# Attention of a fused decoder layer: turned scores exponentiated out of PSUM, values per batch in four column tiles

### Which function is being tuned?

```python
B, T, D, H, M, F, NP, R = 4, 512, 128, 16, 77, 512, 32, 64
x = layernorm(x + recurrence(x))                       # conv, gates, associative scan, gelu branch
q = heads(x @ Wq + bq); k, v = heads(ctx @ Wk + bk), heads(ctx @ Wv + bv)   # 16 heads of 8
attn = clip(einsum('bhqd,bhkd->bhqk', q, k) * 8 ** -0.5, -1e4, 1e4)
attn = softmax(attn, axis=-1)
x = layernorm(x + einsum('bhqk,bhkd->bqhd', attn, v).reshape(B, T, D) @ Wo + bo)
W1 = einsum('k,kir,kro->io', softmax(l1), A1, B1)      # (128, 512), a sum over 32 * 64 = 2048 rows
W2 = einsum('k,kir,kro->io', softmax(l2), A2, B2)      # (512, 128)
out = layernorm(x + gelu(x @ W1) @ W2)
```

### What does the change do?

- Scores: four matmuls of 308 columns per tile, each in a bank of its own (banks 0 to 3), shifted by half. The shifted scores have three buffers instead of two.
- ScalarE caps both halves, as relu(-z). TensorE turns the capped scores, not the probabilities, into a ring of two PSUM banks, four 128 x 128 pieces to a bank; ScalarE's exponential reads them there and writes the turned probabilities to SBUF, which takes the place of the copies.
- Values: once per batch of 512 tokens instead of per tile. Twelve matmuls, three for each group of four heads, with 32 stationary columns and 512 moving ones, write the four 32-partition quarters of a bank (the four column tiles). The sums come from a second set of twelve, against an indicator in place of the column of ones. Sums are turned to token-major, inverted, spread over 8 channels, turned back and multiplied with the weighted values.
- Second layer norm, projection and their turns go by batch. The last batch's values, projection and norm run among the feed-forward matmuls.
- W2 is summed transposed, in 16 matmuls with 512 columns, and turned with four transposes; it now starts behind W1's copy. The q stack of batch 0, the gate products and the weighting of B2 are reordered.

```diff
-VC = HD + 1
+GC = D // NG
+GT = 3
+CH = 4
+NZ = 3
...
+        vhat = sb("vhat", [P, B, 2, 2, GT, GC])
+        z = ab[:, 0:NZ * 2 * PADW].rearrange("p (s c) -> p s c", s=NZ)
+        at = NZ * 2 * PADW
+        PW = 2 * RT * T
+        pT0 = ab[:, at:at + PW].rearrange("p (i t) -> p i t", t=T)
+        dT = ab[:, at + PW:at + PW + T]
+        oT = ab[:, at + PW + T:at + PW + 2 * T]
+        pT1 = a2f[:, 0:PW].rearrange("p (i t) -> p i t", t=T)
+        onT = a2f[:, PW:PW + T]
...
+        w2t = a2f[:, PW + 2 * T:PW + 3 * T]
+        rx = a2f[:, PW + 3 * T:PW + 4 * T]
+        pT = [pT0, pT1]
...
             def compose_w2(lo, hi):
-                for n in range(lo, hi):
-                    j, k = divmod(n, KT)
-                    if n == 0:
-                        pe.wait_ge(s_y, B)
+                for k in range(lo, hi):
+                    if k == 0:
+                        pe.wait_ge(s_w1, 1)
                         pe.wait_ge(s_b2w, 1)
-                    if n == W2_LATE:
-                        pe.wait_ge(s_z, NT)
-                    if j == 0 and k % (KT // 2) == 0:
+                    if k % (KT // 2) == 0:
                         pe.wait_ge(ld["a2a" if k == 0 else "a2b"], 16)
-                    o = FB[:, j * D:(j + 1) * D] if n < W2_LATE else bank[2][:, 0:D]
-                    last = mm(o, a2[:, k, j * P:(j + 1) * P], b2s[:, k],
-                              start=(k == 0), stop=(k == KT - 1))
-                    if n + 1 in (W2_LATE, FT * KT):
+                    last = mm(MB, b2s[:, k], a2[:, k], start=(k == 0), stop=(k == KT - 1))
+                    if k == KT - 1:
                         last.then_inc(s_w2ps, 1)
+            def turn_w2():
+                pe.wait_ge(s_w2t, 1)
+                for j in range(FT):
+                    last = nc.tensor.transpose(MB[:, j * P:(j + 1) * P], w2t[:, j * P:(j + 1) * P], idn[:])
+                last.then_inc(s_w2ps, 1)
...
             def scores(t):
                 b = t // TPB
-                if t == 0:
-                    pe.wait_ge(s_q0h, NG)
-                    pe.wait_ge(s_q0l, NG)
-                elif t % TPB == 0:
+                if t % TPB == 0 and t > 0:
                     pe.wait_ge(s_qs[b % 2], 16 * 4 * NG * (2 if b == 3 else 1))
                 if t % TPB == 0:
                     pe.wait_ge(s_ks, b + 1)
-                if t >= 1:
-                    pe.wait_ge(s_z, t)
-                for g in range(NG):
-                    lo = g * QUAD
-                    while lo < (g + 1) * QUAD:
-                        hi = min((g + 1) * QUAD, (lo // 512 + 1) * 512)
-                        last = mm(SC[:, lo:hi], qs[:, b % 2, g, (t % TPB) * P:(t % TPB + 1) * P],
-                                  ks[:, b, g, lo - g * QUAD:hi - g * QUAD], start=True, stop=True)
-                        lo = hi
-                last.then_inc(s_sps, 1)
...
+                    for g in (2 * half, 2 * half + 1):
+                        if t == 0:
+                            pe.wait_ge(s_q0h, g + 1)
+                            pe.wait_ge(s_q0l, g + 1)
+                        last = mm(bank[g][:, 0:QUAD], qs[:, b % 2, g, (t % TPB) * P:(t % TPB + 1) * P], ks[:, b, g],
+                                  start=True, stop=True)
+                    last.then_inc(s_sps, 1)
...
-            def weigh_values(t, f):
-                pe.wait_ge(s_pt, 2 * t + f + 1)
-                if t == 0 and f == 0:
-                    pe.wait_ge(s_x1t, B)
-                    pe.wait_ge(s_ones, 1)
-                if t % TPB == 0 and f == 0:
-                    pe.wait_ge(s_vhat, t // TPB + 1)
-                if t >= 1 and f == 0:
-                    pe.wait_ge(s_ots, t)
-                for i in range(RT):
-                    last = mm(AT[:, f * P:(f + 1) * P], vhat[:, t // TPB, f, i].rearrange("p h c -> p (h c)"),
-                              ptb[:, f, i * P:(i + 1) * P], start=(i == 0), stop=(i == RT - 1))
-                last.then_inc(s_ot, 1)
...
+            def turn_scores(t):
+                for c in range(3 if t % 2 else 2):
+                    pe.wait_ge(s_c1 if c else s_c0, t + 1)
+                    o = ring_bank(("piece", chunk_of(t, c)))
+                    if c < 2:
+                        tiles = [(t, CH * c + i) for i in range(CH)]
+                    else:
+                        tiles = [(u, 2 * CH + i) for i in range(2) for u in (t - 1, t)]
+                    for n, (u, i) in enumerate(tiles):
+                        last = nc.tensor.transpose(o[:, n * P:(n + 1) * P], z[:, u % NZ, i * P:(i + 1) * P], idn[:])
+                    last.then_inc(s_ptps, 1)
+            def key_tile(g, j):
+                return g // 2 * RT + g % 2 * (RT - GT) + j
+            def sum_probs(b, lo, hi):
+                if lo == 0:
+                    pe.wait_ge(s_pt, 10 * (b + 1))
+                    if b == 0:
+                        pe.wait_ge(s_ql, B - 1)
+                    else:
+                        pe.wait_ge(s_dt, b)
+                for j in range(lo, hi):
+                    for g in range(NG):
+                        last = mm(DB[g * GC:(g + 1) * GC], ind[:, g % 2, j], pT[b % 2][:, key_tile(g, j)],
+                                  start=(j == 0), stop=(j == GT - 1))
+                if hi == GT:
+                    last.then_inc(s_den, 1)
+            def weigh_values(b, lo, hi):
+                if lo == 0:
+                    pe.wait_ge(s_vhat, b + 1)
+                    if b == 0:
+                        pe.wait_ge(s_w2, 1)
+                    else:
+                        pe.wait_ge(s_ots, b)
+                for j in range(lo, hi):
+                    for g in range(NG):
+                        last = mm(MB[g * GC:(g + 1) * GC], vhat[:, b, g // 2, g % 2, j], pT[b % 2][:, key_tile(g, j)],
+                                  start=(j == 0), stop=(j == GT - 1))
+                if hi == GT:
+                    last.then_inc(s_o, 1)
+            def turn_sums(b):
+                pe.wait_ge(s_dt, b + 1)
+                o = ring_bank(("sums", b))
+                for i in range(TPB):
+                    last = nc.tensor.transpose(o[:, i * P:(i + 1) * P], dT[:, i * P:(i + 1) * P], idn[:])
+                last.then_inc(s_dnps, 1)
+            def turn_inverse(b):
+                pe.wait_ge(s_rx, b + 1)
+                o = ring_bank(("inverse", b))
+                for i in range(TPB):
+                    last = nc.tensor.transpose(o[:, i * P:(i + 1) * P], rx[:, i * P:(i + 1) * P], idn[:])
+                last.then_inc(s_rtps, 1)
...
+            for i in range(1, NT + 1):
+                turn_scores(i - 1)
+                if i < 4:
+                    compose_w2(9 + 3 * (i - 1), min(9 + 3 * i, KT))
+                if i == 4:
+                    turn_w2()
+                b, j = divmod(i - 4, 4)
+                if j == 0 and b >= 1:
+                    project(b - 1)
+                if i < NT:
+                    if j == 0 and b >= 0:
+                        sum_probs(b, 0, 2)
+                    if j == 1 and b >= 0:
+                        sum_probs(b, 2, 3)
+                        weigh_values(b, 0, 1)
+                    if j == 2 and b >= 0:
+                        turn_sums(b)
+                    if j == 2 and b >= 1:
+                        turn_ln2(b - 1)
+                    if j == 2 and b >= 0:
+                        weigh_values(b, 1, 3)
+                    if j == 3 and b >= 0:
+                        turn_inverse(b)
+                if i + 1 < NT:
+                    scores(i + 1)
...
             ffn_hidden(0, 0)
-            turn_back(NT - 1)
-            compose_w2(58, FT * KT)
-            turn_attention(NT - 1)
-            turn_ln2(NT - 3)
-            project(NT - 1)
+            sum_probs(3, 0, GT)
             ffn_hidden(0, 1)
-            turn_ln2(NT - 2)
             ffn_hidden(0, 2)
+            weigh_values(3, 0, GT)
+            turn_sums(3)
             ffn_hidden(0, 3)
-            turn_ln2(NT - 1)
-            for b in range(1, B + 1):
-                if b < B:
-                    for j in range(FT):
-                        ffn_hidden(b, j)
-                for u in range(NU // B * (b - 1), NU // B * b):
-                    ffn_out(u)
+            ffn_hidden(1, 0)
+            turn_ln2(2)
+            turn_inverse(3)
+            ffn_hidden(1, 1)
+            ffn_hidden(1, 2)
+            project(3)
+            ffn_hidden(1, 3)
+            ffn_out(0)
+            ffn_out(1)
+            for j in range(FT):
+                ffn_hidden(2, j)
+            ffn_out(2)
+            turn_ln2(3)
+            ffn_out(3)
+            for j in range(FT):
+                ffn_hidden(3, j)
+            for u in range(4, NU):
+                ffn_out(u)
...
             def cap(t):
-                act.wait_ge(s_z, t + 1)
-                z = zb[t % 2][:, HALF:2 * HALF]
-                fn(z, z, ACT.Relu, scale=-1.0).then_inc(s_zn, 1)
-            def probs(t, f):
```

(221 more changed lines are left out.)

391 lines of the change are left out of this document (133 added, 258 removed).

### What did one profiled run look like?

The page is one execution under the profiler, slowest core; times in us unless marked ns, Lnnn a source line. Parts: engine busy times, 40 slices in busy tenths (PEclk is TensorE's granted clock), DMA queues, the critical chain, the costliest instruction groups (busy, mean ns, idle before and its releaser), DMA issues.

```text
span 179.1 us, 3294 instructions
## 1 busy us (share of the span) xinstructions
PE 163.3 (91%) x1088; PEld 129.8 (72%) x1088; DVE 131.4 (73%) x287; ACT 121.8 (68%) x236; POOL 75.2 (42%) x141
## 2 busy tenths in 40 slices
PE   0999949999986999999999999999999999999970
PEld 0345315445757889799999999999999863866870
DVE  0589997989549869999999999999982230327393
ACT  2689999910581889778888888888888477152200
POOL 0006389548993799932222222222222240213051
PEclk9999996999999999999999999999999999999998
DMA  4999999910341034343003420000000000010123
GB/s 99 239 326 436 401 448 417 428 68 5 106 134 53 2 92 103 86 103 87 5 13 69 101 60 4 0 0 4 0 4 0 0 2 4 0 31 29 33 59 88
DMA packets 8001, 18.53 MB, mean 103 GB/s; under 512 B 1857, under 2 KB 4289, under 8 KB 7216
## 3 DMA queue, kind: packets, MB, share of 16 engines
q1 hardware_dynamic: 7984, 18.32, 31.0%
HBM read 12.81 MB, written 1.05 MB: 77 GB/s over the span
## 4 chain that ended last, share of the span: by engine, by line
PE 60%; DVE 20%; ACT 7%; POOL 5%; issue 3%; DMA 2%; SPq 1%; POOLq 0%; DVEq 0%
PE ps L483 18%; PE ps L470 8%; DVE x L850 7%; PE ps L380 7%; PE ps L456 6%; PE ps L587 6%; PE ps L605 5%; PE ps L397 3%; POOL rs L1111 2%; PE ps L516 2%; DMA lg<-in_logits 2%; DVE kst L870 2%; ACT x1p L692 2%; DVE mx L921 2%; ACT qs L703 1%
## 5 line engine op out<-in xcount | busy, mean ns | idle before, releaser
L483 PE MATMUL ps<-b1s,vhat 128*72 128x128 f32 x320 | 40.2, 273 | 0.0
L483 PEld LDWEIGHTS ps<-b1s,vhat 128*72 128x72 f32 x320 | 35.4, 143 | 0.0
L1110 POOL TENSOR_SCALAR ve<-mv 128x1 f32<-128x1 f32 (+1 forms) x20 | 4.2, 210 | 52.4 <-DVE mv L974 48.5
L921 DVE TENSOR_REDUCE mx<-ps 128x16 f32<-128x1232 f32 x16 | 23.0, 1438 | 1.5 <-PE ps L456 0.4
L730 ACT COPY b1s<-ps 128x640 f32<-128x640 f32 x32 | 22.0, 688 | 1.5 <-PE ps L470 1.3
L470 PE MATMUL ps<-idn,b1s 128*128 128x128 f32 x160 | 22.8, 273 | 0.1
L470 PEld LDWEIGHTS ps<-idn,b1s 128*128 128x128 f32 x160 | 17.5, 141 | 0.6 <-issue 0.5
L397 PEld LDWEIGHTS ps<-b2s,a 128*128 128x128 f32 x128 | 15.9, 192 | 2.4 <-issue 2.4
L456 PE MATMUL ps<-ks,qs 128*128 128x308 f32 (+2 forms) x96 | 15.4, 296 | 1.9 <-issue 1.9
L397 PE MATMUL ps<-b2s,a 128*128 128x128 f32 x128 | 16.9, 275 | 0.0
L794 ACT ACTIVATE b1s<-ps 128x512 f32<-128x512 f32 x16 | 9.3, 600 | 10.4 <-PE ps L587 10.4
(11 more groups left out here) (116 smaller groups left out, 333.5 us busy)
## 6 DMA issues: line engine op xcount, KB each, us to landing
b1s<-in_b SPq DMA_DIRECT2D x2, 2048.0 KB, 16.4
a<-in_a2T SPq DMA_DIRECT2D x2, 2048.0 KB, 25.9
qs<-gx SPq DMA_DIRECT2D x24, 64.0 KB, 2.0
qs<-uu SPq DMA_DIRECT2D x24, 64.0 KB, 2.0
xc<-in_xT SPq DMA_DIRECT2D x4, 256.0 KB, 5.5
a<-in_a1T SPq DMA_DIRECT2D x1, 1024.0 KB, 9.8
b2s<-in_b SPq DMA_DIRECT2D x1, 1024.0 KB, 15.5
out<-a SPq DMA_DIRECT2D x8, 128.0 KB, 1.8
```

What stands on the lines that cost most here:

```text
L483: last = mm(AT[:, f * P:(f + 1) * P], vhat[:, t // TPB, f, i].rearrange("p h c -> p (h c)"), ptb[:, f, i * P:(i + 1) * P], start=(i == 0), ...
L921: v.tensor_reduce(mx[:], SC.rearrange("p (h m) -> p h m", m=M), AX_X, ALU.max).then_inc(s_top, 1)
```

### How long did it take before?

| | us |
|---|---|
| time, median of 3 runs | 181.14 (181.05 to 181.65) |
| the profiled execution's own time | 180.93 |
| its span in the profile | 179.1 |
| TensorE (PE) matmul busy | 163.3 (91%) |
| TensorE weight load (PEld) busy | 129.8 (72%) |
| VectorE (DVE) busy | 131.4 (73%) |
| ScalarE (ACT) busy | 121.8 (68%) |
| GpSimd (POOL) busy | 75.2 (42%) |

### What happened to the run time?

New time over old: 1.103, so slower.

The changed kernel takes 202.44 us (198.85 to 204.75), before 181.39 us beside it: the ratio is 1.103 (95% interval 1.088 to 1.117), slower by about 10%. The profiled span is 202.1 us; before, it was 179.1 us in an execution of 180.93.

A forecast was written before the change was run, and what follows sets the result against it. TensorE alone was taken to bound the kernel from 75 us on. From 181 us, values and sums add 11.6, scores save 3, turning W2 adds 0.4, q stack and third buffer save 3: 187 us, range 171 to 193.

The forecast's parts named there:

- The step on the column tiles: Values and sums on TensorE: only neighbouring tiles' records overlap, so a batch costs 11.6 us, adding 11.6 us in all.
- TensorE still bounds the loop: From 75 us on, TensorE alone forms the chain of waits, 4.56 us per token tile, with VectorE and ScalarE close behind.
- The rival of the forecast: Values and sums: four tiles stream together, 5.2 us per batch; VectorE and ScalarE stop at about 173 us; faster given 0.38.
- The second cap stays off the chain: Per token tile: ScalarE's added second cap does not lengthen the chain of waits while TensorE is slower; no time charged.
- Four score matmuls in place of six save 3 us: Scores on TensorE: fewer matmuls save about 0.2 us for each of 16 tiles, about 3 us.
- The earlier q stack and third buffer return 3 us: Reordered q stack and third score buffer: together they may save 3 us.
- the sum: Whole kernel: 181 + 11.6 - 3 + 0.4 - 3 = 187 us, the 0.4 us being for turning W2.

### Why was the prediction wrong?

The forecast was 187 us, slower, with a range of 171 to 193. It was slower, but at 202.4 us and for another reason, so that the direction came out right by luck.

- **The main cause.** TensorE did not get more work, as forecast, but less (busy 158.2 against 163.3 us); what grew is its idle time, from 15.8 to 43.9 us of the span. Of 23 us lost in the profiled executions, 12.0 lie between the maxima of tiles 0 and 4 and 6.6 between those of tiles 4 and 15. In the first stretch VectorE's clip of 16 values stood 6.4 us while GpSimd ran without a break, and TensorE's next instruction waited 10.0 us behind it. Making GpSimd wait for that one clip cut the stretch from 34.7 to 26.1 us. The long stand is not in every execution: in a run with only the second norm moved to a later tile, in which GpSimd was not made to wait, the clip took 0.73 us and the stretch 29.0, so the stand is worth 5.7 to 8.6 us. With gates for the later clips too, and TensorE issuing the scores of tiles 1 and 2 earlier, the stretch was 22.2 us, no longer than before the change (22.7). In the second stretch ScalarE's caps of both halves, now on the way from VectorE to TensorE, cost 4.5 us: with them left out it took 52.2 instead of 56.7 us (50.1 before, with caps too, so not all of the 4.5 us need be the change's).
- **The step on the column tiles failed.** It was taken that the two records of a matmul must follow each other and that so two tiles at most overlap, by which a batch's sums and values cost 11.6 us. In the last batch, where each set runs in one go, they cost 2 x 2.71 = 5.4 us: the records run in fours. Against 8.7 us before this saves TensorE 3.3 us per batch, about 13 us in all, where 11.6 us more were forecast. The Trainium skill, "TensorEngine Tiling (Array Packing)", section "Theoretical Speedup", gives up to four times; the trace agrees (10.3 / 2.71 = 3.8). The Trainium skill, "TensorE: Matmul & The Clock Gate", section "The mechanism", has matmuls start in strict order. Whether they did is neither shown nor refuted here: four records at a time only say that the two records of a matmul need not follow each other at once.
- **"TensorE still bounds the loop" failed with it.** Freed of 13 us, it idled 12 of 66 us there. The rival of the forecast, 173 us with all four tiles together, also missed: it let VectorE and ScalarE be the next limit by their busy time, but they are busy 48.2 and 44.9 of those 66 us. The chain of waits there goes from one engine to the other almost at every step; that this chain is the limit is a reading of it, borne out in part by the run without caps.
- **"The second cap stays off the chain" failed.** ScalarE's caps stand in the chain of waits, and both together cost the 4.5 us above; the second one alone was not tried.
- **"Four score matmuls in place of six save 3 us" was too much.** Between the maxima of tiles 4 and 15 TensorE was busy 0.85 us a tile with them instead of 0.96, which makes about 1.7 us over 16 tiles, on an engine that has time to spare.
- **"The earlier q stack and third buffer return 3 us" failed.** The first maxima came 3.1 us later (59.3 against 56.3 us). VectorE was late twice, and both times beside GpSimd work that the change had moved there: its convolution took 14.2 us instead of 12.5, with two of the gate products on GpSimd beside it where GpSimd had stood idle, and its first product of the recurrence stood 3.3 us instead of 1.8 beside the weighting of B2. This was read, not tried.
- **W2's new place, for which the sum had nothing but 0.4 us of turns, is not settled.** Leaving out 10.3 us of its matmuls moved the time by 1.5 us only, but without them the granted clock from 63 to 75 us was 0.64 instead of 1.00, and TensorE's other work ahead of tile 2 took 6.4 us instead of 3.9.
- **What stays open.** Edits of order and waits alone, with the same work, brought the ratio from 1.103 to 1.050. Of the rest, about 5 us come before the maxima of tile 0 in the last of those runs, 4.6 us between tiles 4 and 15. No single place in the order there explains those: a second norm one tile later gave 2 us, VectorE's inversion moved gave nothing, and scores issued earlier lost 11 us there. Leaving out the caps together with the other edits was not tried, nor was a ring of more than two banks.

### What carries over to other kernels?

When a change takes work from the engine that bounds the loop, the time need not fall to that of the next busiest engine: here the chain of hand-overs was longer than either. Count how often an item crosses engines and how far ahead each stage may run, and keep that distance. Ask as well what else the freed or moved engine now runs beside: a 0.17 us instruction on VectorE cost 5.7 to 8.6 us because a row of GpSimd instructions came to lie next to it. It did so in some executions only, so one profile of a kernel is not enough to price such a wait. And when filler is taken from an engine that waits, look at its clock before reading the result: here it fell to 0.64, and the work that was left grew by 2.5 us.

### What did the hardware show?

- A VectorE `tensor_scalar` over 16 fp32 values per partition can stand through a whole row of GpSimd instructions: 6.37 us through seven, 9.88 us through twelve; beside such rows it also took 0.44 us (in the kernel before), 2.31 us, and 0.73 us beside four instructions of 0.67 us. The Trainium skill, "SBUF — State Buffer", section "Who interferes with whom", has the two engines share a port pair and says that, when a VectorE instruction uses both of its pairs, whichever engine issues first holds the shared one for the whole instruction and the other blocks. No run here shows which ports the clip used. The 0.73 us fit a wait for one instruction; the 6.37 and 9.88 us differ, as the clip stood until the row ended.
- Four 32-column tiles of fp32 matmuls with 512 columns run in groups of four records per 0.45 us (24 records in 2.71 us).
- After 10.0 us of waiting TensorE worked at 0.76 of 2.4 GHz on average from 75 to 90 us, part of it at the lower level of 1.2 GHz, where two 512-column records took 1.91 us; with the wait cut to 3.8 us they took 1.02 us. The length of the wait is not all: with three quarters of W2 left out, four 128-column turns took 1.04 us instead of 0.63, as at the lower level, after a wait of only 3.6 us.
